# Wide cross attention: one key tile's transposes put off into the next half repetition

## The chip, the cores and the metric

The kernel runs on one core of a Trainium2 chip. Its time is the device time of one execution in microseconds (us), and lower is better. The engines are TensorE (PE in the profile, its weight loads PEld), VectorE (DVE), ScalarE (ACT), GpSimd (POOL) and SyncE (SP). Each works through its own list of instructions in order, and they release each other by semaphores.

## The reference

The program is a two-layer decoder of six residual stages on x (8 batches, 256 tokens, 128 channels). The change touches the fifth, a cross attention with 16 heads of 64 channels over 1601 context rows per batch:

```
q = jnp.einsum('bsd,dhe->bshe', inputs_q, Wq) + bq
k = jnp.einsum('bsd,dhe->bshe', inputs_kv, Wk) + bk
v = jnp.einsum('bsd,dhe->bshe', inputs_kv, Wv) + bv
q = q / jnp.sqrt(jnp.asarray(HD, dtype=q.dtype))
scores = jnp.einsum('bqhd,bkhd->bhqk', q, k)
weights = jax.nn.softmax(scores, axis=-1)
ctx = jnp.einsum('bhqk,bkhd->bqhd', weights, v)
out = jnp.einsum('bqhd,hde->bqe', ctx, Wo) + bo
```

## The kernel before

The key and value weights are folded into the query and output sides, so a head needs only the context rows themselves. `cross_heads` runs 8 x 16 = 128 repetitions, one per batch and head, numbered n. A repetition (`step`) has two halves, q = 0 and 1, one for each 128 query rows. Each half has scores for 128 rows against 1601 keys (12 matmuls in PSUM banks 0 to 3, each product of a high and a low part: lines 703 to 705), the row maximum of them on DVE (`shifts`, L905, L910, L913), the exponentials on ACT (`exps`, L853) into `probs`, and 13 transposes of `probs` on PE (`transposes`, L723), by 128 keys each. The 13 tiles form four groups j = 0 to 3 of 4, 4, 4 and 1 tiles. A transposed group goes to a PSUM bank, ACT copies it rounded into `phi` (`highs`, L829), and DVE subtracts to get the rest, `plo` (`lows`, L892). Only then is the bank free. There are three such banks, and groups 0 and 3 share one:

```python
turned = [ps[:, (4 + j % 3) * BANK:(5 + j % 3) * BANK] for j in range(4)]
q_ps, out_ps = turned[2][:, 0:2 * P], turned[2][:, 2 * P:BANK]
```

The bank of group 2 also holds the next query's product (`project`, L689) and the finished head's output (`output`, L758). So the transposes of group 2 in the first half's unit wait until ACT has taken the query (`take_query`, L844) and DVE has added the output to x (`add_output`, L929).

When both halves are transposed, `mix_tiles` (L748 to L750) multiplies the 13 tiles with the context rows, three matmuls per tile, for 256 query rows at once. The mixing of repetition n-1 begins late in repetition n (tiles 0 to 4) and ends early in n+1 (tiles 5 to 12).

Everything is ordered by hand: each engine has its own `step`. PE's is scores of half 0, transposes of the previous repetition's half 1 and mixing of the one before it, scores of half 1, `project`, `output`, transposes of half 0 and the first mixing of the previous repetition. Semaphore `plo_ready` counts the groups that DVE finished, four per unit u = 2n + q. In the repetitions 0, 1, 14 and 15 of a batch `turn_context` also transposes a quarter of the next batch's context (L736), which `key_highs` (L836) and `key_lows` (L898) split; the first scores of a batch wait for the last quarter.

Of the kernel before, what the change touches and what calls it, by code (L numbers as in the profile page):

```python
# [524 lines left out]
def cross_heads(nc, g, d, name, A, B, cb, hT):  # L525
# [5 lines left out]
    with ExitStack() as ctx:  # L531
# [47 lines left out]

        EARLY = 5  # L580
# [100 lines left out]
        def _(pe):  # L681
            def project(m, b):

                pe.wait_ge(a_copied, m + 1)
                if isinstance(m, int) and m < 3:
                    wait(pe, q_taken, m)
                else:
                    pe.wait_ge(plo_ready, (2 * m - 5) * NG + 3)
                pe.matmul(q_ps, a_head[:, 0:P], hT[:, bass.ds(b * (2 * P), 2 * P)], start=True, stop=True)\  # L689
                    .then_inc(q_product, 1)  # L690
# [36 lines left out]
            def turn_context(b, slot, j, n):  # L727

                pe.wait_ge(raw_loaded[slot], (b - slot) * 16 + 32)
                if n is not None:  # L730
                    pe.wait_ge(plo_ready, 2 * n * NG + 2)
# [8 lines left out]
            def mix_tiles(n, k, slot, tiles):  # L740
# [3 lines left out]
                for t in tiles:  # L744
                    if t % 4 == 0 or t == tiles[0]:
                        pe.wait_ge(plo_ready, u * NG + t // 4 + 1)
# [16 lines left out]
            def step(b, h, k, slot, before):  # L763
# [7 lines left out]
                if before >= 1:  # L771
                    transposes(n - 1, 1, (0, 1, 2), turns)
                if before >= 2:
                    mix_tiles(n - 2, k, slot_of(h, slot, 2), range(EARLY, EARLY + 4))
                if before >= 1:
                    transposes(n - 1, 1, (3,))
                if before >= 2:
                    mix_tiles(n - 2, k, slot_of(h, slot, 2), range(EARLY + 4, KT))
                scores(n, slot, k, 1)
# [3 lines left out]
                else:  # L783
                    pe.wait_ge(plo_ready, (2 * n - 1) * NG + 3)
# [19 lines left out]
            transposes(LAST, 1, (0, 1, 2), NG * BATCHES)  # L804
            transposes(LAST, 1, (3,))
            pe.wait_ge(plo_ready, (2 * LAST + 1) * NG + 3)
# [15 lines left out]
        def _(act):  # L822
            def highs(n, k, q, groups):
                u = n * 2 + q
                if q == 0:
                    wait(act, mix_product, n - 1)
                for j in groups:
                    act.wait_ge(transposed, u * NG + j + 1)
# [31 lines left out]
            def step(b, h, k, slot, before):  # L860
                n = b * HEADS + h
                if before >= 1:
                    highs(n - 1, 1 - k, 1, (0, 1))
                exps(n, k, 0)
                if before >= 1:
                    highs(n - 1, 1 - k, 1, (2, 3))
                if before >= 2:
                    take_mix(n - 2)
                if not (is_last(b) and isinstance(h, int) and h >= HEADS - 2):
                    take_query(n + 2, n - 1 if before >= 2 else None)  # L870
                highs(n, k, 0, (0, 1))
                exps(n, k, 1)
                highs(n, k, 0, (2, 3))
# [9 lines left out]
            highs(LAST, 1, 1, range(NG))  # L883
# [3 lines left out]
        def _(dve):  # L887
            def lows(n, k, q, groups):
                u = n * 2 + q
                for j in groups:  # L890
                    dve.wait_ge(phi_ready, u * NG + j + 1)
# [8 lines left out]

            def shifts(b, h, n, q):
                u = n * 2 + q
                for i, (c0, c1) in enumerate(PARTS):
                    dve.wait_ge(scores_ready, u * 2 + i + 1)
                    ins = dve.tensor_reduce(peak[:, q, i:i + 1], score[:, c0:c1], AX.X, ALU.max)  # L905
                ins.then_inc(parts_ready, 1)
                cb_u = cbf[:, bass.ds((b * 2 + q) * HEADS + h, 1)]

                dve.wait_ge(parts_ready, u + 1)
# [23 lines left out]
            def step(b, h, k, slot, before):  # L933
                n = b * HEADS + h
                shifts(b, h, n, 0)
                if before >= 1:
                    lows(n - 1, 1 - k, 1, (0, 1))
                    inverses(n - 1, 1 - k)
                    lows(n - 1, 1 - k, 1, (2, 3))
# [4 lines left out]
                lows(n, k, 0, range(NG))  # L944
# [7 lines left out]
            lows(LAST, 1, 1, range(NG))  # L952
# [1635 lines left out]
```

## Time and profile before

| | us |
|---|---|
| time of 3 runs: median (lowest to highest) | 3587.77 (3571.11 to 3588.91) |
| the profiled execution: its time | 3589.0 |
| its span, first to last instruction | 3587.3 |
| its mean granted TensorE clock, as a share of full speed | 0.925 |
| PE busy in the span | 3119.1 (87%) |
| DVE busy | 2404.7 (67%) |
| ACT busy | 2003.5 (56%) |

Busy times are sums over the whole program, of which the changed stage is the last long one. Matmuls overlap, so the busy time of PE, and the duration of one matmul, are not the time from one matmul's start to the next one's.

### The profile page before, as it was taken

How to read it: one execution, taken by the hardware profiler on the slowest of the kernel's cores; microseconds unless marked ns; L12 is line 12 of the kernel's file. 1: busy time of each engine (PE TensorE's matmuls, PEld its weight loads, DVE VectorE, ACT ScalarE, POOL GpSimd, SP SyncE). 2: the span in 40 equal slices, each digit the busy share in tenths (PEclk: the TensorE clock that was granted, in tenths of full speed). 3: DMA queues.
4: the chain of work that ended last, by engine and by line, in shares of the span. 5: the costliest groups of instructions: out<-in, count | busy, mean ns of one | idle time of the engine just before them, and what ended most of it. 6: DMA issues, size and time to landing. Idle time of an engine off the chain costs nothing. (4 is left out here: it accounts for less than half of the span.)

```text
span 3587.3 us, 64463 instructions
## 1 busy us (share of the span) xinstructions
PE 3119.1 (87%) x20932; PEld 2282.1 (64%) x20932; DVE 2404.7 (67%) x4335; ACT 2003.5 (56%) x4271; POOL 449.6 (13%) x560
## 2 busy tenths in 40 slices
PE   4459999999558877886689999999999999999995
PEld 1333333333225534553579999999989999999995
DVE  5558888888146655664367777777767777777775
ACT  3226777777336645662255565555556556565563
POOL 0230000000023303320011011111101101011010
PEclk8779999999769898998789999999999999999997
DMA  0262111111400000000100000000000000000000
GB/s 15 75 235 55 46 45 48 48 46 41 25 16 1 0 22 1 0 6 3 34 19 0 10 0 10 1 0 10 0 10 1 0 10 0 1 0 1 1 0 14
DMA packets 149030, 76.42 MB, mean 21 GB/s; under 512 B 101026, under 2 KB 139580, under 8 KB 148860
## 3 DMA queue, kind: packets, MB, share of 16 engines
q1 hardware_dynamic: 148860, 74.36, 8.2%
q8 instruction: 81, 1.33, 0.2%
q14 instruction: 89, 0.73, 0.1%
HBM read 52.77 MB, written 21.17 MB: 21 GB/s over the span
## 5 line engine op out<-in xcount | busy, mean ns | idle before, releaser
L892 DVE TENSOR_TENSOR L_xattn_heads_plo<-banks,L_xattn_heads_phi 128x512 fp32r<-128x512 f32 (+1 forms) x1024 | 555.2, 584 | 325.0 <-ACT L_xattn_heads_phi L829 324.3
L829 ACT ACTIVATE L_xattn_heads_phi<-banks 128x512 fp32r<-128x512 f32 (+1 forms) x1024 | 470.4, 519 | 282.5 <-PE banks L723 282.0
L1484 DVE TENSOR_REDUCE L_xattn_heads_peaks<-banks 128x1 f32<-128x802 f32 x512 | 502.3, 989 | 90.7 <-PE banks L1354 82.6
L905 DVE TENSOR_REDUCE L_xattn_heads_peak<-banks 128x1 f32<-128x1024 f32 (+1 forms) x512 | 482.7, 982 | 106.2 <-PE banks L705 101.1
L1462 ACT ACTIVATE L_xattn_heads_probsT<-banks 128x512 f32<-128x512 f32 (+1 forms) x832 | 458.1, 595 | 156.1 <-PE banks L1392 141.1
L748 PE MATMUL banks<-L_xattn_heads_phi,L_xattn_heads_khi 128*128 128x256 f32 (+1 forms) x1664 | 509.0, 306 | 0.0
L853 ACT ACTIVATE L_xattn_heads_probs<-banks,L_xattn_heads_shift 128x1024 f32<-128x1024 f32 (+1 forms) x512 | 472.4, 936 | 34.7 <-DVE L_xattn_heads_shift L913 34.0
L723 PE MATMUL banks<-ident,L_xattn_heads_probs 128*128 128x128 f32 (+1 forms) x3328 | 476.6, 275 | 2.8 <-DVE L_xattn_heads_plo L892 2.8
L750 PE MATMUL banks<-L_xattn_heads_phi,L_xattn_heads_klo 128*128 128x256 f32 (+1 forms) x1664 | 468.3, 281 | 0.0
L749 PE MATMUL banks<-L_xattn_heads_plo,L_xattn_heads_khi 128*128 128x256 f32 (+1 forms) x1664 | 467.9, 281 | 0.0
L703 PE MATMUL banks<-L_xattn_heads_chi,L_xattn_heads_qhi 128*128 128x512 f32 (+1 forms) x1024 | 367.2, 359 | 18.9 <-DVE L_xattn_heads_clo L898 11.3
L723 PEld LDWEIGHTS banks<-ident,L_xattn_heads_probs 128*128 128x128 f32 (+1 forms) x3328 | 377.3, 141 | 3.8 <-issue 3.4
L704 PE MATMUL banks<-L_xattn_heads_clo,L_xattn_heads_qhi 128*128 128x512 f32 (+1 forms) x1024 | 377.2, 368 | 0.0
L705 PE MATMUL banks<-L_xattn_heads_chi,L_xattn_heads_qlo 128*128 128x512 f32 (+1 forms) x1024 | 372.6, 370 | 0.0
L1392 PE MATMUL banks<-L_xattn_qstack,L_xattn_kstack 128*128 128x512 bf16 (+1 forms) x832 | 318.6, 385 | 11.2 <-ACT L_xattn_heads_probsT L1462 10.2
L749 PEld LDWEIGHTS banks<-L_xattn_heads_plo,L_xattn_heads_khi 128*128 128x128 f32 (+1 forms) x1664 | 315.0, 189 | 0.0
L748 PEld LDWEIGHTS banks<-L_xattn_heads_phi,L_xattn_heads_khi 128*128 128x128 f32 (+1 forms) x1664 | 314.3, 189 | 0.0
L750 PEld LDWEIGHTS banks<-L_xattn_heads_phi,L_xattn_heads_klo 128*128 128x128 f32 (+1 forms) x1664 | 313.6, 188 | 0.0
L1354 PE MATMUL banks<-L_xattn_kstack,L_xattn_qstack 128*128 128x401 bf16 x1024 | 268.6, 345 | 30.1 <-DVE banks L1479 25.4
L844 ACT ACTIVATE L_xattn_heads_query<-banks,L_xattn_heads_a_head 128x256 f32<-128x256 f32 x128 | 60.6, 473 | 385.6 <-PE banks L758 376.4
L1368 PE MATMUL banks<-L_xattn_heads_probsT,L_xattn_values 128*9 128x256 f32 (+1 forms) x3328 | 258.1, 382 | 0.0
L648 POOL CAST L_xattn_heads_qhi<-L_xattn_heads_query 128x256 fp32r<-128x256 f32 x128 | 51.3, 401 | 1479.5 <-ACT L_xattn_heads_query L844 1479.5
(375 smaller groups left out, 4635.0 us busy)
## 6 DMA issues: line engine op xcount, KB each, us to landing
L_xattn_keys<-L_xattn_kv_parts SPq DMA_DIRECT2D x24, 400.2 KB, 5.6
L_xattn_kstack<-L_xattn_keys SPq DMA_DIRECT2D x64, 150.1 KB
L_xattn_values<-L_xattn_kv_values SPq DMA_DIRECT2D x8, 936.0 KB, 7.3
L_xattn_values<-L_xattn_values SPq DMA_DIRECT2D x32, 234.0 KB
L_xattn_kstack<-L_xattn_keys SPq DMA_DIRECT2D x64, 100.1 KB
L_xattn_context_raw<-in_ctx_dram SPq DMA_DIRECT2D x8, 768.0 KB
L_xattn_heads_raw<-in_ctx_dram SPq DMA_DIRECT2D x8, 768.0 KB
L_xattn_kstack<-L_xattn_keys SPq DMA_DIRECT2D x64, 50.0 KB
```

The costliest lines, as they stand in the source:

```text
L704: pe.matmul(score[:, c0:c1], qhi[k][:, rows], clo[slot][:, c0:c1], start=False, stop=False)
L705: ins = pe.matmul(score[:, c0:c1], qlo[k][:, rows], chi[slot][:, c0:c1], start=False, stop=True)
L723: ins = pe.transpose(turned[j][0:rows, (t - t0) * P:(t - t0 + 1) * P], probs[q][:, t * P:t * P + rows], g.ident[:, :])
L748: pe.matmul(mix, khi[slot][0:rows, t, :], phi[k][0:rows, t, :], start=(t == 0), stop=False)
L749: pe.matmul(mix, khi[slot][0:rows, t, :], plo[k][0:rows, t, :], start=False, stop=False)
L750: ins = pe.matmul(mix, klo[slot][0:rows, t, :], phi[k][0:rows, t, :], start=False, stop=(t == KT - 1))
L829: act.activation(turned_into(phi, k, q, j), turned_group(turned[j], j), ACT.Copy)\
L853: act.activation(probs[q][:, c0:c1], score[:, c0:c1], ACT.Exp, bias=shift[:, q:q + 1], accum_out=total[:, k, q, i:i + 1]).then_inc(exp_don ...
L892: dve.tensor_tensor(turned_into(plo, k, q, j), turned_group(turned[j], j), turned_into(phi, k, q, j), ALU.subtract).then_inc(plo_ready, 1)
L905: ins = dve.tensor_reduce(peak[:, q, i:i + 1], score[:, c0:c1], AX.X, ALU.max)
L1462: act.activation(probsT[(j * KT + t) % PROBS_RING][0:rows_, r, :], score[i % SCORE_RING][0:rows_, :], ACT.Exp)\
L1484: dve.tensor_reduce(peaks[parity][:, 2 * q + i, c % 2:c % 2 + 1], half[c % 2][:, :, 0:WINDOW_KEYS], AX.XY, ALU.max).then_inc(chunk_taken, 1)
```

## The change

A unit's one-tile group 3 is transposed only after the next half's scores, and the groups come in the order 1, 0, 2, 3 on PE, ACT and DVE. With that, the transposes that were spread between mixing tiles stand together, and so does the mixing. On DVE the two parts of a row maximum are now apart, with `lows` of the put-off group between them; on ACT `highs` of that group is put in likewise. The waits' values follow from a new `place`. The number of matmuls, copies and subtractions is the same.

```diff
+        ORDER = (1, 0, 2, 3)
+        def place(u, j):
+            return u * NG + ORDER.index(j) + 1
@@ transposes
-                    wait(pe, plo_ready, u * NG + 1 if j == 3 else (u - 1) * NG + (4 if j == 0 else j + 1))
+                    wait(pe, plo_ready, place(u, 0) if j == 3 else place(u - 1, 3 if j == 0 else j))
@@ step of PE
                 scores(n, slot, k, 0)
                 if before >= 1:
-                    transposes(n - 1, 1, (0, 1, 2), turns)
+                    transposes(n - 1, 0, (3,))
+                    transposes(n - 1, 1, (1, 0, 2), turns)
                 if before >= 2:
-                    mix_tiles(n - 2, k, slot_of(h, slot, 2), range(EARLY, EARLY + 4))
+                    mix_tiles(n - 2, k, slot_of(h, slot, 2), range(EARLY, KT))
+                scores(n, slot, k, 1)
                 if before >= 1:
                     transposes(n - 1, 1, (3,))
-                if before >= 2:
-                    mix_tiles(n - 2, k, slot_of(h, slot, 2), range(EARLY + 4, KT))
-                scores(n, slot, k, 1)
...
                 if before >= 2:
                     output(n - 2, earlier(b, h, 2)[1])
-                transposes(n, 0, (0, 1), turns)
+                transposes(n, 0, (1, 0, 2), turns, n + 3 if asks else None, n - 1 if before >= 2 else None)
                 if before >= 1:
-                    mix_tiles(n - 1, 1 - k, slot_of(h, slot, 1), range(0, 3))
-                transposes(n, 0, (2,), None, n + 3 if asks else None, n - 1 if before >= 2 else None)
-                if before >= 1:
-                    mix_tiles(n - 1, 1 - k, slot_of(h, slot, 1), range(3, EARLY))
-                transposes(n, 0, (3,))
+                    mix_tiles(n - 1, 1 - k, slot_of(h, slot, 1), range(0, EARLY))
@@ step of ACT
                 if before >= 1:
-                    highs(n - 1, 1 - k, 1, (0, 1))
+                    highs(n - 1, 1 - k, 0, (3,))
+                    highs(n - 1, 1 - k, 1, (1, 0))
                 exps(n, k, 0)
                 if before >= 1:
-                    highs(n - 1, 1 - k, 1, (2, 3))
+                    highs(n - 1, 1 - k, 1, (2,))
                 if before >= 2:
                     take_mix(n - 2)
+                if before >= 1:
+                    highs(n - 1, 1 - k, 1, (3,))
...
-                highs(n, k, 0, (0, 1))
+                highs(n, k, 0, (1, 0))
                 exps(n, k, 1)
-                highs(n, k, 0, (2, 3))
+                highs(n, k, 0, (2,))
@@ step of DVE
+                peak_part(n, 0, 0)
+                if before >= 1:
+                    lows(n - 1, 1 - k, 0, (3,))
+                peak_part(n, 0, 1)
                 shifts(b, h, n, 0)
                 if before >= 1:
-                    lows(n - 1, 1 - k, 1, (0, 1))
+                    lows(n - 1, 1 - k, 1, (1, 0))
                     inverses(n - 1, 1 - k)
-                    lows(n - 1, 1 - k, 1, (2, 3))
+                    lows(n - 1, 1 - k, 1, (2,))
+                peak_part(n, 1, 0)
+                if before >= 1:
+                    lows(n - 1, 1 - k, 1, (3,))
+                peak_part(n, 1, 1)
                 shifts(b, h, n, 1)
...
-                lows(n, k, 0, range(NG))
+                lows(n, k, 0, (1, 0, 2))
```

First place: PE in the inner loop of a batch, from the last scores of half 1 to the end of the repetition. Rows of 128x4 transposes are a whole group, the 65-row one is group 3, and a mixing tile is three rows, of which each run's first stands here. Before:

```order
L705 MATMUL banks<-L_xattn_heads_chi,L_xattn_heads_qlo 128x66
...
L689 MATMUL banks<-L_xattn_hT,L_xattn_heads_a_head 128x256
...
L758 MATMUL banks<-L_xattn_B,L_xattn_heads_mixed 128x128 x2
...
L723 MATMUL banks<-ident,L_xattn_heads_probs 128x128 x4
L29 REGISTER_ALU
L723 MATMUL banks<-ident,L_xattn_heads_probs 128x128 x4
L748 MATMUL banks<-L_xattn_heads_phi,L_xattn_heads_khi 128x256
...
L29 REGISTER_ALU
L723 MATMUL banks<-ident,L_xattn_heads_probs 128x128 x4
L748 MATMUL banks<-L_xattn_heads_phi,L_xattn_heads_khi 128x256
...
L29 ISA
L723 MATMUL banks<-ident,L_xattn_heads_probs 65x128
```

The same stretch of the changed kernel, where the functions stand six lines lower:

```order
L711 MATMUL banks<-L_xattn_heads_chi,L_xattn_heads_qlo 128x66
L29 ISA
L729 MATMUL banks<-ident,L_xattn_heads_probs 65x128
L690 REGISTER_ALU
L694 ISA
L695 MATMUL banks<-L_xattn_hT,L_xattn_heads_a_head 128x256
...
L764 MATMUL banks<-L_xattn_B,L_xattn_heads_mixed 128x128 x2
...
L729 MATMUL banks<-ident,L_xattn_heads_probs 128x128 x4
L29 REGISTER_ALU
L729 MATMUL banks<-ident,L_xattn_heads_probs 128x128 x4
L29 REGISTER_ALU
L729 MATMUL banks<-ident,L_xattn_heads_probs 128x128 x4
L754 MATMUL banks<-L_xattn_heads_phi,L_xattn_heads_khi 128x256
```

Behind `output` (L758, now L764) there stood two groups, three mixing tiles, the third group, two mixing tiles and the single tile; now three groups stand in one piece, then five mixing tiles, and the single tile of the other unit stands ahead of `project`.

Second place: DVE in the same loop, from the first row maximum of half 0 on. Before:

```order
L905 TENSOR_REDUCE L_xattn_heads_peak<-banks 128x1
L904 REGISTER_ALU
L905 TENSOR_REDUCE L_xattn_heads_peak<-banks 128x1
L909 REGISTER_ALU
L910 ISA
L910 SCALAR_TENSOR_TENSOR L_xattn_heads_peak<-L_xattn_heads_peak,L_xattn_cb 128x1
L913 TENSOR_TENSOR L_xattn_heads_shift<-L_xattn_cb,L_xattn_heads_peak 128x1
```

The changed kernel there:

```order
L910 TENSOR_REDUCE L_xattn_heads_peak<-banks 128x1
L897 ISA
L898 TENSOR_TENSOR L_xattn_heads_plo<-banks,L_xattn_heads_phi 65x128
L909 REGISTER_ALU
L910 TENSOR_REDUCE L_xattn_heads_peak<-banks 128x1
L916 ISA
L917 ISA
L917 SCALAR_TENSOR_TENSOR L_xattn_heads_peak<-L_xattn_heads_peak,L_xattn_cb 128x1
L919 REGISTER_ALU
L920 TENSOR_TENSOR L_xattn_heads_shift<-L_xattn_cb,L_xattn_heads_peak 128x1
```

The subtraction of the single tile (65x128) moved from the end of a unit's four in between the two row maxima, where DVE now also waits for ACT's copy of it. The same is so in half 1.

## Rows read from the trace of the kernel before

**Rows 1.** By stretch: length, busy us (count) of PE, PEld, DVE, ACT, POOL; granted clock.

```profile
2400.00:2800.00 400.00, 394.79 (x2832) 368.89 (x2832) 285.55 (x600) 235.01 (x539) 51.14 (x95) 0.99 0.02 5
3001.18:3014.36 13.18, 13.18 (x97) 12.32 (x96) 9.53 (x20) 7.89 (x20) 1.38 (x3) 1.00 0.00 0
```

**Rows 2.** Waits from 1900 to 3500 us: total, times, longest.

```profile
DVE L_xattn_heads_plo L892 <- ACT L_xattn_heads_phi L829: 300.8, 241, 1.5
...
PE banks L703 <- DVE L_xattn_heads_clo L898: 11.3, 6, 2.0
```

**Rows 3.** Timeline of PE: start, duration, line. Two halves and the next one's start.

```profile
3003.52 0.68 PE L689 MATMUL banks<-L_xattn_hT,L_xattn_heads_a_head 128*128 x2
...
3004.48 1.04 PE L723 MATMUL banks<-ident,L_xattn_heads_probs 128*128 128x128 f32 x8
3005.28 0.36 PE L748 MATMUL banks<-L_xattn_heads_phi,L_xattn_heads_khi 128*128 128x256 f32 x1
3005.48 0.28 PE L749 MATMUL banks<-L_xattn_heads_plo,L_xattn_heads_khi 128*128 128x256 f32 x1
...
3006.43 0.60 PE L723 MATMUL banks<-ident,L_xattn_heads_probs 128*128 128x128 f32 x4
...
3010.03 1.53 PE L723 MATMUL banks<-ident,L_xattn_heads_probs 128*128 128x128 f32 x12
...
3014.36 0.40 PE L703 MATMUL banks<-L_xattn_heads_chi,L_xattn_heads_qhi 128*128 128x512 f32 x1
...
3016.71 0.68 PE L689 MATMUL banks<-L_xattn_hT,L_xattn_heads_a_head 128*128 x2
```

**Rows 4.** Timeline of DVE after the scores that begin at 3014.36.

```profile
3015.96 1.89 DVE L905 TENSOR_REDUCE L_xattn_heads_peak<-banks 128x1 f32<-128x1024 f32 x2 [0.59 <-PE banks L705]
...
3018.25 0.16 DVE L913 TENSOR_TENSOR L_xattn_heads_shift<-L_xattn_cb,L_xattn_heads_peak 128x1 f32<-128x1 f32 x1
3018.53 0.61 DVE L929 SCALAR_TENSOR_TENSOR x_residual<-banks,L_xattn_heads_inverse,x_residual 128x128 f32 x2
```

**Rows 5.** Timeline of ACT in the same stretch.

```profile
3010.72 1.08 ACT L829 ACTIVATE L_xattn_heads_phi<-banks 128x512 fp32r<-128x512 f32 x2 [1.99 <-PE banks L723]
...
3018.02 0.47 ACT L844 ACTIVATE L_xattn_heads_query<-banks,L_xattn_heads_a_head 128x256 f32<-128x256 f32 x1 [3.07 <-PE banks L758]
...
3019.35 1.13 ACT L853 ACTIVATE L_xattn_heads_probs<-banks,L_xattn_heads_shift 128x1024 f32<-128x1024 f32 x1
```

**Rows 6.** By line and shape, 1900 to 3500 us: count, busy, mean ns.

```profile
L905 DVE TENSOR_REDUCE L_xattn_heads_peak<-banks 128x1 f32<-128x1024 f32 x238 | 289.8, 1218 | 88.7 <-PE banks L705 83.7 <-issue 5.1
...
L892 DVE TENSOR_TENSOR L_xattn_heads_plo<-banks,L_xattn_heads_phi 65x128 fp32r<-65x128 f32 x238 | 65.9, 277 | 0.0
...
L829 ACT ACTIVATE L_xattn_heads_phi<-banks 65x128 fp32r<-65x128 f32 x238 | 66.1, 278 | 0.0
```

**Rows 7.** Timeline of PE and ACT in the second repetition, where nothing is mixed.

```profile
1828.87 0.29 PE L723 MATMUL banks<-ident,L_xattn_heads_probs 128*65 128x128 f32 x1 [1.55 <-DVE L_xattn_heads_plo L892]
...
1829.17 0.19 ACT L853 ACTIVATION_READ_ACCUMULATOR L_xattn_heads_probs<-banks,L_xattn_heads_shift 128x1 f32 x1
...
1829.41 0.50 PE L703 MATMUL banks<-L_xattn_heads_chi,L_xattn_heads_qhi 128*128 128x512 f32 x1 [0.25 <-ACT L_xattn_heads_probs L853]
```

**Rows 8.** Timeline of DVE and PE at a batch's first scores.

```profile
2886.08 0.21 DVE L898 TENSOR_TENSOR L_xattn_heads_clo<-banks,L_xattn_heads_chi 128x65 fp32r<-128x65 f32 x1
...
2886.53 0.49 PE L703 MATMUL banks<-L_xattn_heads_chi,L_xattn_heads_qhi 128*128 128x512 f32 x1 [1.98 <-DVE L_xattn_heads_clo L898]
...
2890.37 0.47 PE L723 MATMUL banks<-ident,L_xattn_heads_probs 128*128 128x128 f32 x1
```

**Rows 9.** By stretch, columns as in rows 1, at the places of rows 7 and 8.

```profile
1825.80:1829.40 3.60, 1.82 (x15) 1.42 (x14) 3.52 (x8) 2.33 (x5) 0.00 (x0) 1.00 0.00 0
1829.40:1832.80 3.40, 3.39 (x19) 2.90 (x19) 2.36 (x5) 1.56 (x5) 0.00 (x0) 1.00 0.02 5
...
2886.50:2890.40 3.90, 3.87 (x13) 3.15 (x13) 1.23 (x1) 0.00 (x0) 0.00 (x0) 0.61 0.72 200
```

More of the change, by code:

```diff
@@ L687, in project @@
                 else:
-                    pe.wait_ge(plo_ready, (2 * m - 5) * NG + 3)
+                    pe.wait_ge(plo_ready, place(2 * m - 5, 2))
                 pe.matmul(q_ps, a_head[:, 0:P], hT[:, bass.ds(b * (2 * P), 2 * P)], start=True, stop=True)\
@@ L730, in turn_context @@
                 if n is not None:
-                    pe.wait_ge(plo_ready, 2 * n * NG + 2)
+                    pe.wait_ge(plo_ready, place(2 * n, 1))
                 wait(pe, clo_ready, b * NG + j)
@@ L745, in mix_tiles @@
                     if t % 4 == 0 or t == tiles[0]:
-                        pe.wait_ge(plo_ready, u * NG + t // 4 + 1)
+                        pe.wait_ge(plo_ready, place(u, t // 4))
                     rows = P if t < KT - 1 else TAIL
@@ L803, in _ @@
             mix_tiles(LAST - 1, 0, 1, range(EARLY, KT))
-            transposes(LAST, 1, (0, 1, 2), NG * BATCHES)
+            transposes(LAST, 0, (3,))
+            transposes(LAST, 1, (1, 0, 2), NG * BATCHES)
             transposes(LAST, 1, (3,))
-            pe.wait_ge(plo_ready, (2 * LAST + 1) * NG + 3)
+            pe.wait_ge(plo_ready, place(2 * LAST + 1, 2))
             output(LAST - 1, HEADS - 2)
@@ L824, in highs @@
                 u = n * 2 + q
-                if q == 0:
+                if q == 0 and 1 in groups:
                     wait(act, mix_product, n - 1)
                 for j in groups:
-                    act.wait_ge(transposed, u * NG + j + 1)
+                    act.wait_ge(transposed, place(u, j))
                     act.activation(turned_into(phi, k, q, j), turned_group(turned[j], j), ACT.Copy)\
@@ L882, in _ @@
             take_mix(LAST - 1)
-            highs(LAST, 1, 1, range(NG))
+            highs(LAST, 1, 0, (3,))
+            highs(LAST, 1, 1, ORDER)
             take_mix(LAST)
@@ L890, in lows @@
                 for j in groups:
-                    dve.wait_ge(phi_ready, u * NG + j + 1)
+                    dve.wait_ge(phi_ready, place(u, j))
                     dve.tensor_tensor(turned_into(plo, k, q, j), turned_group(turned[j], j), turned_into(phi, k, q, j),
@@ L899, in key_lows, with peak_part @@
                     .then_inc(clo_ready, 1)
+            def peak_part(n, q, i):
+                c0, c1 = PARTS[i]
+                dve.wait_ge(scores_ready, n * 4 + q * 2 + i + 1)
+                dve.tensor_reduce(peak[:, q, i:i + 1], score[:, c0:c1], AX.X, ALU.max).then_inc(parts_ready, 1)
             def shifts(b, h, n, q):
                 u = n * 2 + q
[L903 to L906, printed above, removed]
                 cb_u = cbf[:, bass.ds((b * 2 + q) * HEADS + h, 1)]
-                dve.wait_ge(parts_ready, u + 1)
+                dve.wait_ge(parts_ready, u * 2 + 2)
                 dve.scalar_tensor_tensor(out=peak[:, q, 2:3], in0=peak[:, q, 0:1], scalar=peak[:, q, 1:2], in1=cb_u,
@@ L951, in _ @@
             inverses(LAST, 1)
-            lows(LAST, 1, 1, range(NG))
+            lows(LAST, 1, 0, (3,))
+            lows(LAST, 1, 1, ORDER)
             add_output(LAST - 1, 0, BATCHES - 1)
```

2 lines of the change are left out of this document (1 added, 1 removed).

## The prediction

> **What bounds the kernel now.** I read the busy times by stretch first. In the changed stage a 400 us stretch has PE busy for 394.79 us, DVE for 286 and ACT for 235, at a granted clock of 0.99, and a single repetition takes 13.18 us, all of it busy on PE [rows 1]. A busy PE may still be waiting between matmuls, so the second view is the list of waits: over 1600 us PE waits 11.3 us in 6 waits, all at a batch's first scores, while DVE waits 300.8 us for ACT's copies [rows 2]. PE is therefore the bound, and DVE and ACT have slack. The third view, the timeline, gives the slots. Eight transposes take 1.04 us with the last one's 0.27 us tail, so one takes (1.04 - 0.27) / 7 = 0.11 us from start to start, and a group of four 0.44. A mixing matmul takes (3006.43 - 3005.48) / 8 = 0.12, a mixing tile 0.355, one half's scores 3016.71 - 3014.36 = 2.35, and `project` with `output` 3004.48 - 3003.52 = 0.96 [rows 3].
>
> **What the change can save.** It takes away three changes from transposing to another kind of matmul per repetition: two into mixing and one into scores. The first mixing matmul after transposes is recorded with 0.36 us where its neighbour has 0.28 [rows 3], which looks like 0.08 per change. But starts tell what a change costs: from the first of eight transposes at 3004.48 to the second mixing matmul at 3005.48 are 1.00 us, and eight slots of 0.11 and one of 0.12 are 1.00 too [rows 3]. So I count nothing for it. One small gap is there: the twelve transposes from 3010.03 on take 1.53 - 0.27 = 1.26 for eleven slots of 0.11 = 1.21, 0.05 more [rows 3]. I count that 0.05 as saved, since the wait added at this place covers it. The work itself is unchanged on all engines.
>
> **What it adds, in half 0.** Take the first scores' start as zero. PE starts the put-off single tile when the scores have been issued, at 2.35. Right behind stand group 1 (from 2.46) and group 0, which PE wants to start at 2.90. Group 0 goes to the single tile's bank, so it must wait until ACT has copied and DVE has subtracted that tile. The transpose ends at 2.35 + 0.29 = 2.64 [rows 7], or 2.62 by the 0.27 tail of a full tile. ACT follows 0.04 behind PE (the fourth transpose of the twelve starts at 3010.41 and ends at 3010.68, ACT starts at 3010.72 [rows 3, 5]) and takes 0.278 [rows 6]: done at 2.93. DVE has by then done the first maximum, which begins 3015.96 - 3014.36 = 1.60 after the scores and takes 1.218, to 2.82 [rows 4, 6], so it is free. It starts at about 2.96 and takes 0.277 [rows 6]: 3.24. The time until PE moves again no row shows for just this wait. From below: 1829.41 against the end of ACT's part at 1829.36, 0.05 [rows 7]. From above: 2886.53 against DVE's end at 2886.29, 0.24 [rows 8]. I take 0.15, the middle, since this wait is on DVE but needs no second one. PE goes on at 3.39 and loses 0.49 (0.39 to 0.58).
>
> The cover that is gone is seen in rows: in the second repetition, where no mixing stood between the groups and the single tile, PE waited 1.55 us for `plo` [rows 7]. There DVE had both maxima and two large subtractions ahead of it; here only one small one, so I take the walk.
>
> **What it adds, in half 1.** Again from the scores' start. The single tile is transposed at 2.35, `project` and `output` follow, group 1 starts at 2.46 + 0.96 = 3.42, group 0 at 3.86 (its bank is free since 3.24), and PE wants group 2 at 4.30. That group needs its bank free of the query and of the output of two repetitions ago. Before, three mixing tiles (1.06 us) stood ahead of it: it started at 3006.43, which is 2.91 after `project`'s start, and DVE's two additions had ended at 3019.14 in the next repetition, 2.43 after `project` at 3016.71 [rows 3, 4]. So it had 0.48 left, less the release of 0.15, and the change takes 1.06 away and gives back 0.11 for the single tile.
>
> DVE also gets there later. Before, both maxima ran together from 1.60 to 3.49 [rows 4]. Now the subtraction ends at 3.24 and the second maximum, 1.89 - 1.22 = 0.67 more, at 3.91 [rows 4, 6]. That is 0.42 later, so the shift ends at 3018.41 - 3014.36 + 0.42 = 4.47. The query, taken before from 3.66 to 4.13, moves by the 0.11 of the single tile to 4.24 [rows 5], so it no longer decides. The additions then take 0.61 [rows 4], to about 5.05, and with 0.15 PE goes on at 5.20: a wait of 0.90. Bounds: 0.80 with the 0.05 release, and 0.99 with 0.24.
>
> What is queued behind: five mixing tiles and the next scores, all on PE, the bound, so nothing absorbs either wait. Sum per repetition: 0.49 + 0.90 - 0.05 = 1.34.
>
> **Is anything else late?** The first exponentials of half 0 can start some 0.2 after the shift at 4.47 and take 1.13 plus the 0.2 of their sum [rows 5, 7], done at about 6.0. PE wants them at 3.39 + 0.88 + eight tiles of 0.355 = 7.1. In half 1 ACT had started them at 4.99 [rows 5] and now does at 5.1, done at 6.4; PE wants them at 5.20 + 0.44 + 1.77 = 7.4. Both have a us left, so no further wait. The mixing tiles need groups that were subtracted a half earlier.
>
> **The sum.** Of 128 repetitions two open the stage and seven more begin a batch; 119 are ordinary: 119 x 1.34 = 159 us. At a batch's begin PE waited 1.98 us for the context's last quarter [rows 8]. That chain runs over ACT and DVE, hardly moves, and now overlaps the 0.90, so such a border costs only the 0.44 of half 0: 3 us for seven. After that wait the granted clock was 0.61, which is partly the lower level, 1.2 GHz, and the scores took 2890.37 - 2886.53 = 3.84 instead of 2.35, 1.49 more [rows 3, 8, 9]. With PE idle for only 1.1 there now, I let half of about six such falls go: -5. First and last repetitions come out even. Total +157. The profiled execution's 3589.0 (1.2 over the median) becomes 3746; I say 3745.
>
> **Will the longer waits lower the clock?** In rows, no: from 1825.8 to 1829.4 PE did only transposes and 1.78 us of nothing, at 1.00, and stayed at 1.00 after [rows 9]. The new waits are 0.5 and 0.9, well apart. The Trainium skill (TensorE: Matmul & The Clock Gate, Part 4: PE-mode transpose) says that transposes do not count as activity and that full clock is not engaged by them, which would speak against gathering them. In this trace the row just named, transposes and idle alone at full clock, is against it. By the rule the fall of rival C would come in each repetition; by the row it does not.
>
> **Rivals.**
> A. Only half 1's wait bites, since DVE or ACT frees the single tile's bank in time: for it speaks that DVE is free at 2.82 and waits for ACT anyway; against it, after the single tile has streamed, ACT, DVE and the release take 0.75 us in this walk, and group 1 gives 0.44 from its start. 119 x 0.85 - 5 = +96: 3685. Chance 0.09.
> B. Faster: PE really loses 0.08 at each change of kind. Three fewer in 126 repetitions are 30 us: 3559. It decides only if both waits are covered, that is if the bank is free by 2.90 and the additions are done by 4.30, and if the starts of rows 3 mislead. Chance 0.09.
> C. The clock falls in each repetition: 1.49 more each, 126 x 1.49 = 188 on top: 3933. For it: the falls at borders. Against it: rows 9. Chance 0.06.
> D. The waits are covered and changes of kind cost nothing: no change, 3589. The 0.48 left before says how near it was, but 0.95 less cover says no. Chance 0.05.
> The forecast, both waits and full clock: 0.71.
>
> **Numbers.** The forecast's own range is from 3745 - 119 x 0.20 = 3721 to 3745 + 119 x 0.18 = 3766, a little wider for the 0.3 us of overlaps that I rounded: 3710 to 3780. To leave out no more than 2 in 10 I take in A: 3680 to 3780. A measurement of this kernel tells about 0.5%, 18 us. Faster is B, 0.09; the same is D, 0.05; slower are the forecast, A and C, 0.86.
>
> **What would show it.** After: PE's list of waits gets two new kinds, each some 126 times: transposes waiting for DVE's `plo` of the single tile, 0.4 to 0.6 us, and transposes waiting for `x_residual`'s additions, 0.8 to 1.0. A repetition takes 14.5 us instead of 13.18, the busy us of PE stay, and the clock stays near 1. If PE shows no idle ahead of group 2, the step on the additions is wrong; if the wait at group 0 is far from 0.5, that on the single tile's chain. The number is most easily wrong through the release time taken from between 0.05 and 0.24, which stands in it twice per repetition.

## The result and the profile after

The changed kernel takes 3766.32 us (median of 4 runs, 3764.84 to 3767.05) beside 3588.34 for the kernel before (median of 4 runs): 1.0506 times as long, 95% interval 1.0485 to 1.0527, or 178 us more. The forecast was 3745, so 157 more.

The page of the changed kernel; busy us with the share of the span.

```profile
span 3765.3 us, 64614 instructions
...
PE 3156.0 (84%) x20932; PEld 2267.4 (60%) x20932; DVE 2447.0 (65%) x4335; ACT 2060.1 (55%) x4271; POOL 448.3 (12%) x560
```

Its stretches, columns as in [rows 1]. The first is the 400 us in which PE was busy for 394.79; the last holds a batch's first scores, which had a clock of 0.61 before [rows 9].

```profile
2400.00:2800.00 400.00, 364.46 (x2563) 329.45 (x2562) 268.75 (x546) 226.71 (x490) 42.48 (x85) 1.00 0.02 5
...
2994.40:2998.30 3.90, 3.58 (x21) 2.94 (x22) 1.97 (x3) 0.87 (x2) 0.00 (x0) 1.00 0.77 210
```

PE is idle for 35.5 us of the 400 at a granted clock of 1.00. Its waits in the stage: in all, times, longest.

```profile
PE banks L729 <- DVE x_residual L936: 112.5, 120, 1.3
...
PE banks L729 <- DVE L_xattn_heads_plo L898: 29.6, 119, 0.3
```

These are the two forecast kinds, about as often as forecast. The list counts a wait only from the modelled end of the last transpose, so its sizes (0.94 and 0.25 each) are too small; starts tell them. PE from the start of half 1's scores over half 0's to the next repetition:

```profile
3001.67 0.40 PE L709 MATMUL banks<-L_xattn_heads_chi,L_xattn_heads_qhi 128*128 128x512 f32 x1
...
3004.03 0.30 PE L729 MATMUL banks<-ident,L_xattn_heads_probs 128*65 128x128 f32 x1
3004.17 0.60 PE L695 MATMUL banks<-L_xattn_hT,L_xattn_heads_a_head 128*128 x2
...
3005.05 1.04 PE L729 MATMUL banks<-ident,L_xattn_heads_probs 128*128 128x128 f32 x8
3007.01 0.63 PE L729 MATMUL banks<-ident,L_xattn_heads_probs 128*128 128x128 f32 x4 [0.93 <-DVE x_residual L936]
...
3012.04 0.74 PE L729 MATMUL banks<-ident,L_xattn_heads_probs 128*65 128x128 f32 x5
3013.03 1.09 PE L729 MATMUL banks<-ident,L_xattn_heads_probs 128*128 128x128 f32 x8 [0.25 <-DVE L_xattn_heads_plo L898]
```

In half 1, groups 1 and 0 start at 3005.05 and group 2 at 3007.01, 1.96 later where eight slots of 0.11 are 0.88: the wait is **1.08**. In half 0 the single tile starts at 3012.04 and group 0 at 3013.03, 0.99 later. The tile takes 0.14 (as from 3004.03 to 3004.17), group 1 takes 0.44, and the wait is **0.41**. PE waits for work of ACT and DVE, shown first; the last fence is GpSimd, which runs beside them:

```profile
3004.37 0.27 ACT L831 ACTIVATE L_xattn_heads_phi<-banks 65x128 fp32r<-65x128 f32 x1 [2.11 <-PE banks L729]
3005.40 0.47 ACT L846 ACTIVATE L_xattn_heads_query<-banks,L_xattn_heads_a_head 128x256 f32<-128x256 f32 x1 [0.76 <-PE banks L764]
...
3012.38 0.27 ACT L831 ACTIVATE L_xattn_heads_phi<-banks 65x128 fp32r<-65x128 f32 x1 [1.89 <-PE banks L729]
```

```profile
3003.28 1.22 DVE L910 TENSOR_REDUCE L_xattn_heads_peak<-banks 128x1 f32<-128x1024 f32 x1 [0.87 <-PE banks L711]
3004.67 0.29 DVE L898 TENSOR_TENSOR L_xattn_heads_plo<-banks,L_xattn_heads_phi 65x128 fp32r<-65x128 f32 x1 [0.17 <-ACT L_xattn_heads_phi L831]
3004.88 0.74 DVE L910 TENSOR_REDUCE L_xattn_heads_peak<-banks 128x1 f32<-128x577 f32 x1
3005.79 0.22 DVE L917 SCALAR_TENSOR_TENSOR L_xattn_heads_peak<-L_xattn_heads_peak,L_xattn_cb 128x1 f32<-128x1 f32 x1 [0.17 <-DVE L_xattn_heads_peak L910]
3006.05 0.30 DVE L920 TENSOR_TENSOR L_xattn_heads_shift<-L_xattn_cb,L_xattn_heads_peak 128x1 f32<-128x1 f32 x1
3006.27 0.59 DVE L936 SCALAR_TENSOR_TENSOR x_residual<-banks,L_xattn_heads_inverse,x_residual 128x128 f32 x2
...
3012.69 0.29 DVE L898 TENSOR_TENSOR L_xattn_heads_plo<-banks,L_xattn_heads_phi 65x128 fp32r<-65x128 f32 x1 [0.17 <-ACT L_xattn_heads_phi L831]
```

```profile
3005.93 0.40 POOL L654 CAST L_xattn_heads_qhi<-L_xattn_heads_query 128x256 fp32r<-128x256 f32 x1 [14.33 <-ACT L_xattn_heads_query L846]
```

In half 1 the additions end at 3006.86 and PE moves at 3007.01, 0.15 later. In half 0 the subtraction ends at 3012.98 and PE moves 0.05 later, at 3013.03.

### The profile page after: what moved, and what is told of

It reads as the page before. It is cut to its first block and busy times, and to the rows that moved or that the text cites. A ratio compares the mean times of both kernels' runs of the same rounds, so it can differ in the third digit from the quotient of the medians.

```text
span 3765.3 us, 64614 instructions
## 1 busy us (share of the span) xinstructions
PE 3156.0 (84%) x20932; PEld 2267.4 (60%) x20932; DVE 2447.0 (65%) x4335; ACT 2060.1 (55%) x4271; POOL 448.3 (12%) x560
## 5 line engine op out<-in xcount | busy, mean ns | idle before, releaser
L831 ACT ACTIVATE L_xattn_heads_phi<-banks 128x512 fp32r<-128x512 f32 (+1 forms) x1024 | 517.1, 519 | 670.0 <-PE banks L729 669.7
L898 DVE TENSOR_TENSOR L_xattn_heads_plo<-banks,L_xattn_heads_phi 128x512 fp32r<-128x512 f32 (+1 forms) x1024 | 578.6, 585 | 329.7 <-ACT L_xattn_heads_phi L831 329.5
L910 DVE TENSOR_REDUCE L_xattn_heads_peak<-banks 128x1 f32<-128x1024 f32 (+1 forms) x512 | 504.0, 984 | 239.7 <-PE banks L711 238.3
L729 PE MATMUL banks<-ident,L_xattn_heads_probs 128*128 128x128 f32 (+1 forms) x3328 | 486.5, 278 | 152.2 <-DVE x_residual L936 118.8
L729 PEld LDWEIGHTS banks<-ident,L_xattn_heads_probs 128*128 128x128 f32 (+1 forms) x3328 | 365.5, 142 | 209.2 <-issue 146.2
L754 PE MATMUL banks<-L_xattn_heads_phi,L_xattn_heads_khi 128*128 128x256 f32 (+1 forms) x1664 | 489.4, 294 | 0.0
L709 PE MATMUL banks<-L_xattn_heads_chi,L_xattn_heads_qhi 128*128 128x512 f32 (+1 forms) x1024 | 357.8, 349 | 12.2 <-ACT L_xattn_heads_probs L855 5.7
L709 PEld LDWEIGHTS banks<-L_xattn_heads_chi,L_xattn_heads_qhi 128*128 128x128 f32 x1024 | 193.7, 189 | 48.0 <-ACT L_xattn_heads_probs L855 5.8
```

Source lines behind the costliest of these rows:

```text
L709: pe.matmul(score[:, c0:c1], qhi[k][:, rows], chi[slot][:, c0:c1], start=True, stop=False)
L729: ins = pe.transpose(turned[j][0:rows, (t - t0) * P:(t - t0 + 1) * P], probs[q][:, t * P:t * P + rows], g.ident[:, :])
L754: pe.matmul(mix, khi[slot][0:rows, t, :], phi[k][0:rows, t, :], start=(t == 0), stop=False)
L831: act.activation(turned_into(phi, k, q, j), turned_group(turned[j], j), ACT.Copy)\
L898: dve.tensor_tensor(turned_into(plo, k, q, j), turned_group(turned[j], j), turned_into(phi, k, q, j), ALU.subtract).then_inc(plo_ready, 1)
```

## The experiments

Cover means mixing tiles that PE works through while the bank of the next group is not yet free. All sizes per repetition below are periods from one `project` to the next in the traces. The kernel before has 13.13 to 13.19 in the inner loop, the changed one 14.63 to 14.76, 1.47 to 1.57 more, 1.5 in the mean.

### e1: cover put back in half 1

```diff
-                transposes(n, 0, (1, 0, 2), turns, n + 3 if asks else None, n - 1 if before >= 2 else None)
+                transposes(n, 0, (1, 0), turns)
                 if before >= 1:
-                    mix_tiles(n - 1, 1 - k, slot_of(h, slot, 1), range(0, EARLY))
+                    mix_tiles(n - 1, 1 - k, slot_of(h, slot, 1), range(0, 3))
+                transposes(n, 0, (2,), None, n + 3 if asks else None, n - 1 if before >= 2 else None)
+                if before >= 1:
+                    mix_tiles(n - 1, 1 - k, slot_of(h, slot, 1), range(3, EARLY))
```

> The changed kernel, but in half 1 three mixing tiles stand again ahead of group 2 (groups 1 and 0, mixing tiles 0 to 2, group 2, mixing tiles 3 and 4). Theory (two waits that add up: 0.44 us in half 0 for the put-off tile's bank, 1.10 us in half 1 for DVE's additions): three tiles take 1.06 us, so the second wait shrinks to under 0.1 us, the first stays at 0.41 to 0.44, and the time is 3766 - 126 x 1.06 = 3632 us (3620 to 3650). Rival (the new waits only show where the put-off tile and the split maxima delay the whole chain of scores, maximum, exponentials): the wait moves to another line and the time stays above 3700.

Measured 3632.15 us (ratio to before 1.0118, interval 1.0101 to 1.0134). The repetition is 13.60. Of PE's two kinds of wait in the inner loop one is left:

```profile
PE banks L729 <- DVE L_xattn_heads_plo L901: 30.1, 115, 1.8
```

So the wait in half 1 costs 1.1 per repetition, and three tiles cover it: e1 is 134 us faster than the changed kernel.

### e2: cover put back in half 0

```diff
-                    transposes(n - 1, 1, (1, 0, 2), turns)
+                    transposes(n - 1, 1, (1,), turns)
                 if before >= 2:
-                    mix_tiles(n - 2, k, slot_of(h, slot, 2), range(EARLY, KT))
+                    mix_tiles(n - 2, k, slot_of(h, slot, 2), range(EARLY, EARLY + 2))
+                if before >= 1:
+                    transposes(n - 1, 1, (0, 2))
+                if before >= 2:
+                    mix_tiles(n - 2, k, slot_of(h, slot, 2), range(EARLY + 2, KT))
```

> The changed kernel, but in half 0 two mixing tiles (0.71 us) stand between group 1 and group 0. Theory: the wait for the put-off tile's bank (0.44 us) is covered and the one in half 1 stays at 1.1: 3766 - 126 x 0.44 = 3711 us (3700 to 3722). Rival: as group 0 is issued 0.3 us later than in the changed kernel, ACT's exponentials of half 0 and with them the second scores come later, and less than half of it is gained: 3740 or more.

Measured 3704.08 us (1.0322, 1.0305 to 1.034), 62 less than the changed kernel, the repetition 14.20, and now only the other kind is left:

```profile
PE banks L729 <- DVE x_residual L940: 104.0, 111, 1.3
```

### e3: both covers

The two edits together. What is left of the change is the single tile put off, the order 1, 0, 2, 3, and the row maxima apart.

> Both covers of the two runs before this one; the single tile stays put off, the groups stay in the order 1, 0, 2, 3 and the maxima stay split. Theory: the two gains add up, 3766 - 126 x 1.50 = 3577 us (3565 to 3600), which is no change from the kernel before, since neither putting off nor the order costs anything with PE busy throughout. Rival (the split maxima and the added waits cost by themselves): 3620 or more. Rival (each change between transposes and mixing costs PE 0.08 us, so the one change fewer per repetition is a gain): 10 us below the kernel before.

Measured 3587.7 us (1.0005, 0.999 to 1.0019), the repetition 13.10 to 13.24, with PE in the same 400 us stretch nearly as busy as in the kernel before (394.79):

```profile
2400.00:2800.00 400.00, 393.36 (x2820) 365.01 (x2819) 293.09 (x597) 239.94 (x534) 51.21 (x95) 0.99 0.02 5
```

So the rest of the change costs nothing and gains nothing: the loss is the two uncovered waits.

The forecast here was 3577, since the two gains were to add up. By the repetition they do (1.1 and 0.5 alone, 1.5 together), but the times do not: 134 and 62 are 196, and both covers give 179. The difference goes with the clock: the mean granted clock over the whole execution is 0.93 in the middle runs of e1 and e2, but 0.924 to 0.926 in those of e3. Three of the seven border periods in e3's trace are 16.85 to 19.61, where the changed kernel has 15.55 to 15.76 and one of 18.19. One cause is in the lists. Half 1's wait stands right ahead of PE's wait for the context's last quarter and hides part of it. Where it is covered, the second wait is back, 10.6 us in all instead of 4.5. The changed kernel, then e3:

```profile
PE banks L709 <- DVE L_xattn_heads_clo L904: 4.5, 6, 0.9
```

```profile
PE banks L709 <- DVE L_xattn_heads_clo L911: 10.6, 6, 1.9
```

e1 has 10.6 as well and e2 has 4.5, so this alone does not say why the clock is lower in e3 than in e1; that stays open.

### e4 and e8: DVE's additions ahead of its shift

If group 2 waits for the additions, putting them ahead of the two shift instructions must shorten that wait.

```diff
-                shifts(b, h, n, 1)
                 if before >= 2:
                     asks = not (is_last(b) and isinstance(h, int) and h >= HEADS - 2)
                     add_output(n - 2, k, earlier(b, h, 2)[0], n + 3 if asks else None)
+                shifts(b, h, n, 1)
```

> The changed kernel, but DVE adds the output to x ahead of the two small steps of the shift in half 1, so that the additions start when the query is taken and not after the shift. Theory (the wait at group 2 ends with DVE's additions): they start 0.35 us earlier, the wait falls from 1.08 to about 0.73 us, and the time is 3766 - 126 x 0.35 = 3722 us (3712 to 3735); the shift is 0.6 us later, which ACT does not feel, as it has copies to do until then. Rival (the wait belongs to the taken query or the clock): no change, 3766. Rival (the later shift delays the exponentials and the next scores): slower than 3766.

Measured 3762.24 us (1.0475, 1.0449 to 1.0501): a miss by 40 us. Most repetitions are about 0.35 shorter as expected (14.3 to 14.5). But in each batch except the last two take 15.4 and 17.4 to 19.0, which together cost 36 us. One of the longer kind, first GpSimd, then DVE, ACT and PE:

```profile
2384.32 0.40 POOL L654 CAST L_xattn_heads_qhi<-L_xattn_heads_query 128x256 fp32r<-128x256 f32 x1 [12.29 <-ACT L_xattn_heads_query L846]
...
2385.48 3.45 POOL L668 TENSOR_TENSOR L_xattn_heads_klo<-L_xattn_heads_raw,L_xattn_heads_khi 128x1536 fp32r<-128x1536 f32 x1
```

```profile
2385.57 3.38 DVE L920 TENSOR_TENSOR L_xattn_heads_shift<-L_xattn_cb,L_xattn_heads_peak 128x1 f32<-128x1 f32 x1
2388.99 1.11 ACT L855 ACTIVATE L_xattn_heads_probs<-banks,L_xattn_heads_shift 128x1024 f32<-128x1024 f32 x1 [3.76 <-DVE L_xattn_heads_shift L920]
...
2390.24 0.50 PE L709 MATMUL banks<-L_xattn_heads_chi,L_xattn_heads_qhi 128*128 128x512 f32 x1 [2.58 <-ACT L_xattn_heads_probs L855]
```

GpSimd splits the next batch's context rows there. DVE's one-column subtraction, 0.16 us elsewhere, stands until GpSimd's instruction ends. The exponentials and the next scores are late behind it. In the changed kernel the same instruction starts 0.12 after GpSimd's cast of the query (3006.05, 3005.93), and here 1.25 after it (2385.57, 2384.32), where GpSimd has reached the context rows. To test this, e8 adds a wait on GpSimd, ahead of splitting the query and so of what stands behind it:

```diff
                 pool.wait_ge(q_taken, m + 1)
+                if m > 1:
+                    pool.wait_ge(shift_ready, 2 * m - 2)
```

> The kernel with DVE's additions ahead of the shift, and GpSimd's splitting waiting for that shift, so that its instructions of 1.5 and 3.5 us on the context rows can no longer run beside it. Theory (the last run lost at the seventh and eighth repetition of each batch because the shift stood still beside GpSimd): these repetitions fall back to the 14.3 of the others, and the 0.35 per repetition that the earlier additions save shows in the time: 3766 - 126 x 0.35 = 3722 (3710 to 3735). Rival (those repetitions are late for GpSimd's own sake, or the loss lies at the batch borders): about 3762 as without the wait, or above.

Measured 3723.09 us (1.0385, 1.0371 to 1.04), as the theory said, and all repetitions inside the batches are 14.3 to 14.5. The same two instructions in e8, now one after the other:

```profile
2369.26 3.51 POOL L670 TENSOR_TENSOR L_xattn_heads_klo<-L_xattn_heads_raw,L_xattn_heads_khi 128x1536 fp32r<-128x1536 f32 x1
```

```profile
2367.78 0.16 DVE L922 TENSOR_TENSOR L_xattn_heads_shift<-L_xattn_cb,L_xattn_heads_peak 128x1 f32<-128x1 f32 x1
...
2370.43 0.69 DVE L900 TENSOR_TENSOR L_xattn_heads_plo<-banks,L_xattn_heads_phi 128x512 fp32r<-128x512 f32 x1 [1.24 <-ACT L_xattn_heads_phi L833]
```

The last row, with one input from a bank, runs beside GpSimd's 3.51 us at its usual 0.69.

### e7: the same wait on GpSimd alone

In the changed kernel too, half 1's shift instruction takes 0.30 instead of 0.16 [rows 4], beside GpSimd's cast of the query. The edit is e8's wait without the additions moved.

> The changed kernel, with GpSimd's splitting of the query (CAST and TENSOR_TENSOR, and with it the splitting of the context rows behind it) waiting until DVE's shift of half 1 is done. Theory (in half 1 DVE's shift instruction takes 0.30 us instead of 0.16 because GpSimd's cast runs beside it, and what DVE loses there PE loses at group 2): the shift instruction is back at 0.16, PE's wait for the additions falls from 1.08 to 0.94, 126 x 0.14 = 17: 3749 (3740 to 3758). Rival (0.30 has another cause, as the columns or DVE's own queue): no change, 3766.

Measured 3755.78 us (1.0478, 1.0461 to 1.0494), an interval that overlaps the changed kernel's. The number lies in the forecast range, but by luck, as the trace shows. The instruction is back at 0.16:

```profile
2996.50 0.16 DVE L922 TENSOR_TENSOR L_xattn_heads_shift<-L_xattn_cb,L_xattn_heads_peak 128x1 f32<-128x1 f32 x1
2996.69 0.61 DVE L938 SCALAR_TENSOR_TENSOR x_residual<-banks,L_xattn_heads_inverse,x_residual 128x128 f32 x2
```

But the repetition is 14.62 to 14.76, as before the edit, so the price was wrong. In the changed kernel the additions start 0.22 after the shift instruction's start (3006.05, 3006.27), although it is recorded for 0.30; here they start 0.19 after it (2996.50, 2996.69). The stretched instruction delays its follower by 0.03, not 0.14. The stage's own length, by the first and last `project`, in the changed kernel:

```profile
1801.86 1.17 PE L695 MATMUL banks<-L_xattn_hT,L_xattn_heads_a_head 128*128 128x256 f32 x2
...
3668.19 0.60 PE L695 MATMUL banks<-L_xattn_hT,L_xattn_heads_a_head 128*128 128x256 f32 x2
```

and in e7:

```profile
1792.13 1.17 PE L697 MATMUL banks<-L_xattn_hT,L_xattn_heads_a_head 128*128 128x256 f32 x2
...
3657.22 0.60 PE L697 MATMUL banks<-L_xattn_hT,L_xattn_heads_a_head 128*128 128x256 f32 x2
```

The stage takes 1866.3 and 1865.1, 1.2 less and not 17. The two profiled executions are 12.6 us apart (3767.05 and 3754.47), and 9.7 of them lie ahead of the stage, where nothing was edited.

### e6: group 0 right behind the single tile

`ORDER = (0, 1, 2, 3)` in place of `(1, 0, 2, 3)`, and the same in the steps of PE, ACT and DVE.

> The changed kernel with the groups in the order 0, 1, 2, 3, so that in half 0 group 0, which needs the single tile's bank, comes right behind the single tile, and group 1 no longer covers 0.44 us of that wait. Theory (the bank's release is what PE waits for in half 0): that wait grows from 0.41 by 0.44 to 0.85 us; in half 1 group 2 starts when it did, since it waits for the additions, and its wait stays. 126 x 0.44 = 55: 3766 + 55 = 3821 (3805 to 3835), a repetition of 15.1 us. Rival (the loss in half 0 is a cost of gathering the transposes, whatever their order): 3766.

Measured 3818.6 us (1.0649, 1.063 to 1.0669): 52 more than the changed kernel, the repetition 15.07 to 15.19. PE's waits:

```profile
PE banks L729 <- DVE x_residual L936: 94.6, 104, 1.2
...
PE banks L729 <- DVE L_xattn_heads_plo L898: 72.9, 105, 0.8
```

The wait for the bank rose from 0.25 to 0.69 in this list, by the 0.44 of the group that had covered it; the one for the additions did not grow.

### e5: more changes of kind

This is rival B's question put to the kernel before: four more changes between transposes and mixing in each repetition. In half 0 one mixing tile goes between groups 1 and 2, in half 1 one between groups 0 and 1.

```diff
-                    transposes(n - 1, 1, (0, 1, 2), turns)
+                    transposes(n - 1, 1, (0, 1), turns)
                 if before >= 2:
-                    mix_tiles(n - 2, k, slot_of(h, slot, 2), range(EARLY, EARLY + 4))
+                    mix_tiles(n - 2, k, slot_of(h, slot, 2), range(EARLY, EARLY + 1))
+                if before >= 1:
+                    transposes(n - 1, 1, (2,))
+                if before >= 2:
+                    mix_tiles(n - 2, k, slot_of(h, slot, 2), range(EARLY + 1, EARLY + 4))
...
-                transposes(n, 0, (0, 1), turns)
+                transposes(n, 0, (0,))
                 if before >= 1:
-                    mix_tiles(n - 1, 1 - k, slot_of(h, slot, 1), range(0, 3))
+                    mix_tiles(n - 1, 1 - k, slot_of(h, slot, 1), range(0, 1))
+                transposes(n, 0, (1,), turns)
+                if before >= 1:
+                    mix_tiles(n - 1, 1 - k, slot_of(h, slot, 1), range(1, 3))
```

> The kernel before with four more changes between transposes and mixing per repetition: groups and mixing tiles are interleaved more finely, the same matmuls in all. Theory (a change of kind costs nothing beside the matmuls' own slots): the repetition stays at 13.15 us and the time at 3588, within 0.3%. Rival B (each change of kind costs 0.08 us): four more in each of 126 repetitions cost 40 us, 3628; even at half that price it would be 3608.

Measured 3595.92 us (1.0025, 1.0016 to 1.0035): about 9 us for some 500 changes, 0.02 each, and the repetition 0.09 longer. Not nothing, but a quarter of the 0.08. A group, the first matmul of the two mixing tiles behind it, and the next group in e5:

```profile
2500.90 0.60 PE L723 MATMUL banks<-ident,L_xattn_heads_probs 128*128 128x128 f32 x4
2501.25 0.36 PE L748 MATMUL banks<-L_xattn_heads_phi,L_xattn_heads_khi 128*128 128x256 f32 x1
...
2502.05 0.60 PE L723 MATMUL banks<-ident,L_xattn_heads_probs 128*128 128x128 f32 x4
```

The first mixing matmul is recorded with 0.36 but starts 0.35 after a group of 0.44: its longer time lies beside the last transpose. Group and two tiles take 1.15 in all, and the slots 0.44 + 0.71 = 1.15. So at this place nothing is lost, and where the 0.09 of a repetition lies was not looked into.

### e9 and e10: the batch borders, and a version that beats both

The kernel before waits 2 us at each batch's first scores and loses clock there [rows 8, 9]. In e9 the last two quarters of the next batch's context are transposed one repetition earlier:

```diff
-        TURNS = {0: 0, 1: 1, HEADS - 2: 2, HEADS - 1: 3}
+        TURNS = {0: 0, 1: 1, HEADS - 3: 2, HEADS - 2: 3}
...
-                with eng.Fori(1, HEADS // 2 - 1) as pair:
+                with eng.Fori(1, HEADS // 2 - 2) as pair:
                     for k in range(2):
                         step(b, pair * 2 + k, k, slot, 2)
-                for k in range(2):
-                    step(b, HEADS - 2 + k, k, slot, 2)
+                for k in range(4):
+                    step(b, HEADS - 4 + k, k % 2, slot, 2)
```

> The kernel before, with the last two quarters of the next batch's context transposed one repetition earlier (repetitions 13 and 14 instead of 14 and 15 of a batch; two more repetitions stand outside the inner loop for it, the work is the same). Theory (PE waits up to 2 us for the last quarter at each batch's first scores, and the clock falls after that wait): wait and fall go, seven borders by about 3.3 us are 23: 3588 - 23 = 3565 (3558 to 3575), and the periods at the borders come to about 13.6. Rival (the fall has another cause, as the new batch's code or transfers): only the waits go, 7 x 2 = 14, 3574, and the scores after a border still take 3.8 us instead of 2.35.

Measured 3563.19 us beside 3578.5 for the kernel before in the same series (0.9951, 0.9933 to 0.997). The gain is 15 us and not the forecast 23, close in size to the rival's 14; that the time fell into the forecast range is luck, as this series' kernel before was 10 us faster than the 3588 counted from. The trace decides between theory and rival. Of the seven border periods five were 16.85 to 17.03, one 15.23 and one 18.30; six are now 13.16 to 13.18, and the last, where the loop over batches turns round, stays at 17.7 with a wait that no engine ends. The stretch of 400 us, the first scores of the batch that had the clock of 0.61 before, and PE's only wait left in the 1600:

```profile
2400.00:2800.00 400.00, 397.28 (x2860) 371.34 (x2859) 288.59 (x606) 236.46 (x542) 52.52 (x98) 1.00 0.02 5
2874.30:2878.20 3.90, 3.90 (x28) 3.50 (x27) 2.69 (x5) 1.90 (x6) 0.00 (x0) 1.00 0.00 0
```

```profile
PE banks L703 <- issue: 2.7, 1, 2.7
```

The stage is 18.7 us shorter by its `project` rows. With the wait the falls of the clock are gone too: of the seven borders only the one that keeps its wait still has one. The edit moves the transposes of the last quarter as well, but in the changed kernel these stand where they were, and there too the shorter wait came without a fall. So the falls hang on the wait, as far as these kernels show. A wait of this length does not always bring one: the kernel before stood 1.78 us at 3102.41 and kept its clock in the scores behind it, which made the period of 15.23.

```profile
3102.40:3106.30 3.90, 3.89 (x25) 3.51 (x26) 2.12 (x4) 0.77 (x2) 0.00 (x0) 1.00 0.01 2
```

e10 adds the same to e3.

> The changed kernel with mixing tiles put back as cover ahead of both groups that wait (three in half 1, two in half 0), and with the context's last two quarters one repetition earlier as well. Theory: as with both covers alone, the deferral itself is worth nothing beside the kernel before, so this kernel stands where the kernel before with earlier quarters does, 3565 (3558 to 3575), within 0.2% of it. Rival (with the borders clean, fewer changes of kind show): up to 20 us less, 3545.

Measured 3568.68 us (0.9963, 0.9949 to 0.9977), not told apart from e9: even with clean borders the regrouping is worth nothing.

## Why the prediction came out, step by step

**PE is the bound and both waits fall on it.** Shown: e1 and e2 each remove one wait and its share of the repetition, e3 removes both and the loss with them.

**Half 0, 0.49 forecast, 0.41 measured.** The chain was the named one: ACT 0.05 behind the transpose, 0.27 of copy, DVE 0.04 later, 0.29 of subtraction. The release was at the lower bound, 0.05, where I had taken 0.15, and the other steps were 0.05 longer in all, so the chain took 0.99 instead of 1.04. The tile itself took 0.03 more than a slot: this 0.03 is not in the wait, but a cost of its own. One release for both halves, the middle of two bounds, was a guess, and it was right in half 1 alone. e6 confirms it from the other side: less cover by a group, 0.44 more wait.

**Half 1, 0.90 forecast, 1.08 measured: the mis-sized term.** Of the 0.18, 0.04 are PE's: it wanted group 2 at 3005.93, 4.26 after the scores began, not 4.30. The other 0.14 are DVE's: the additions ended 5.19 after the scores' start instead of 5.05. The second maximum ended 0.04 late (3.95 for 3.91), and from there to the shift's start it took 0.43 where the kernel before had 0.40 [rows 4]. From the shift's end at 4.47 the additions' 0.61 come to 5.08 and not to the 5.05 that I wrote, and the walk left out the 0.03 from one instruction to the next. The stretched shift gives another 0.03 (e7), and the additions took 0.02 less. The 0.15 of release was right here. The additions' place in DVE's order is what counts, as e8 shows with 0.35 per repetition.

**Changes of kind cost nothing.** They cost about 0.02 (e5), so three fewer in a repetition should give some 0.06. That is about the difference between the 1.55 of the rows and the 1.5 of the mean below, but e3, with one change fewer than the kernel before, shows no gain, so whether they give it stays open. Rival B's 0.08 is refuted by e5, and its condition, both waits covered, did not hold.

**The 0.05 gap counted as saved** was not: the eight transposes from 3013.03 are recorded with 1.09 where those from 3005.05 have 1.04. The wait did not cover the gap; it stands behind the wait.

**The sum.** In the rows shown, 0.41 + 0.03 in half 0 and 1.08 + 0.03 in half 1 are 1.55; over the batches the repetition is 1.5 longer in the mean, for a forecast 1.34. 119 times the 0.16 are +19.

**Borders.** Forecast +3 and -5, so -2. The seven border periods are 6 us shorter in all: five fell by 1.3 each (to 15.56 to 15.76), since PE's idle time ahead of the scores is 0.6 to 0.9 at six of them, where it was 1.8 to 2.0, and the clock stayed at 1.00 at these six. I had let half of the falls go. That gives back 4 of the 19, so that two misses partly hide each other: 157 + 15 = 172, and the stage by its `project` rows is 171 longer (1866.3 against 3498.26 - 1803.17 = 1695.1).

**No fall of the clock.** Right: 1.00 over the 400 us, with both waits in each repetition and all transposes gathered. The row at 1.00 decides, and rival C is out. The rule of the Trainium skill (TensorE: Matmul & The Clock Gate, Part 4: PE-mode transpose), that transposes do not count as activity in the same way, made no difference here.

**Nothing else late.** Right: the list shows no wait of PE's scores for exponentials in the inner loop. It was nearer than I thought in one way that I had not looked at: DVE's shift beside GpSimd's long instructions (e4).

**First and last repetitions come out even.** Wrong by 8 us. Behind the last `project` 97.1 us (3765.3 - 3668.19) stand against 89.0, while ahead of the first there is 1 less. The stretch from the last `project` to the last addition to x, in the kernel before and in the changed one, and inside the latter the part with the lower clock:

```profile
3498.26:3541.19 42.93, 40.27 (x306) 37.83 (x305) 26.47 (x60) 21.59 (x49) 1.14 (x2) 1.00 0.00 1
```

```profile
3668.19:3717.48 49.29, 42.82 (x306) 38.99 (x304) 27.52 (x61) 22.59 (x50) 1.14 (x2) 0.97 0.00 1
3708.73:3712.14 3.41, 3.41 (x16) 3.41 (x17) 0.90 (x3) 0.07 (x1) 0.00 (x0) 0.50 0.02 5
```

In the stage's end lie 6.4 of the 8 us. PE is idle for 3.8 more, mostly in waits of the two new kinds. It is also busy for 2.6 more, of which an estimated 1.7 are the clock's: it fell to 0.50, the lower level of 1.2 GHz, for 3.4 us. The other 1.7 lie in the sixth stage, where nothing was edited. So 171 us in the stage's repetitions, 6 at its end, 2 behind it and 1 less ahead of it are the 178.

## What to carry to other kernels

When mixing or other long work stands between two users of one buffer, it may be there as cover: before gathering work by kind, walk from the last reader of each buffer to the next writer and count what still lies between. Three tiles (1.06 us) placed ahead of one group were worth 134 us here, and gathering them gained nothing. A wait that is covered can bring back another that it had hidden (the borders, in e1 and e3), so look at the next wait behind it too. Use starts, not recorded durations, to price a change of kind or a stretched instruction: both looked dear (0.08, 0.14) and cost 0.02 and 0.03.

## What was not expected of the hardware

A DVE instruction of one column with both inputs in SBUF took 3.38 us instead of 0.16, until a GpSimd instruction of 3.45 us had ended, and 1.38 beside one of 1.46. A DVE instruction with an input in PSUM ran beside the same GpSimd work at its usual 0.69. The Trainium skill (GPSIMD Engine Reference, Specifications) says that the SBUF interfaces are shared with VectorE, with contention for DVE instructions with two SBUF inputs, and the trace agrees; the size shown here is the whole of the GpSimd instruction. A DVE release of PE took 0.05 us in half 0 and 0.15 in half 1, both on a bank that DVE had read, and so in repetition after repetition; the cause of the difference is not known.
